# Cross attention of a decoder layer: two head pairs per step, shared query and value banks, and weight products in column and row tiles

## What was changed

A step of cross attention (`u`) now handles two head pairs: scores of both into banks 0 to 3, the transposes of the first older pair, the queries of the next two pairs into bank 6, the transposes of the second, and the values of two pairs into bank 7, which the output projection also uses. One copy takes out a bank with two pairs. The transposed probabilities have four places instead of two. The weight products run as pairs of 64-column or 64-row tiles side by side, their banks are emptied by VectorE and ScalarE both, and layer norm of the first six row tiles is moved ahead into that stage. Self attention no longer computes queries for a padded fifth batch, all 8 experts' weights load after the weight products (before, expert 0 came at the last batch of cross attention), and two weights are laid out by side on the host.

Of the diff, removed lines are left out where the code above shows them.

```diff
@@ -93,6 +92,11 @@
     return (issue or p < lag) and (after_first or p >= lag)
 
+def after(b, s, lag):
+
+    return not isinstance(b, int) or 4 * b + s >= lag
+
 def build(nc, a, out):
     ctx = ExitStack()
...
@@ -136,9 +140,12 @@
         wo = xn_flat[:, T:T + 2 * D].rearrange("p (g n) -> p g n", g=2)
         cT = aT_f = q_sb[:, 0:HP, :]
         qc = q_sb[:, HP:HP + 4, :]
+        last_turned = sb("last_turned", [P, 2, 2, N])
+        turned = [cpT[:, 0, :, :, :], cpT[:, 1, :, :, :], q_sb[:, HP + 4:H, :].rearrange("p (i k) n -> p i k n", i=2), last_turned[:, :, :, :]]
         cp_flat, cpT_flat = cp[:, :, :, :].rearrange("p a b n -> p (a b n)"), cpT[:, :, :, :, :].rearrange("p a b c n -> p (a b c n)")
         p_sb = cp_flat[:, 0:4 * 2 * 3 * P].rearrange("p (a b n) -> p a b n", a=4, b=2)
-        u_f, v_f = cp_flat[64:P, 0:H * P], cp_flat[:, H * P:H * P + H * DC]
+        u_f = cp_flat[:, 0:HP * P].rearrange("p (h n) -> p h n", h=HP)
+        v_f = cp_flat[:, HP * P:HP * P + H * DC].rearrange("p (i h n) -> p i h n", i=2, h=HP)
         qw_raw = cp_flat[:, 0:3 * HP * P].rearrange("p (s n) -> p s n", n=P)
         wkT = cp_flat[0:V, 3 * HP * P:3 * HP * P + H * LORA].rearrange("p (h n) -> p h n", h=H)
         wqn = cpT_flat[0:V, 0:H * P].rearrange("p (h n) -> p h n", h=H)
...
@@ -392,148 +396,175 @@
                 for p in range(HP):
                     self_step(b, p, True)
 
+            sides = [(i, slice(64 * i, 64 * i + 64)) for i in range(2)]
+
+            def fold_u(n):
+
+                for pair in range(4 * n, 4 * n + 4):
+                    for i, rows in sides:
+                        nc.tensor.matmul(bank[6 + n][rows, pair % 4 * P:(pair % 4 + 1) * P], wqr_a[:, 2 * pair + i, :],
+                                         wkcq_a[:, 2 * pair + i, :], start=pair % 4 == 0, stop=False, tile_position=(0, 64 * i))
+                for pair in range(4 * n, 4 * n + 4):
+                    for i, rows in sides:
+                        mm = nc.tensor.matmul(bank[6 + n][rows, pair % 4 * P:(pair % 4 + 1) * P], wqr_b[rows, pair, :],
+                                              wkcq_b[rows, pair, :], start=False, stop=pair % 4 == 3, tile_position=(64 * i, 64 * i))
+                mm.then_inc(s["fu_mm"], 1)
+
+            def fold_pairs(pairs, banks, weight, moving, sem):
+                for n, pair in enumerate(pairs):
+                    for i, rows in sides:
+                        mm = nc.tensor.matmul(bank[banks[n // 2]][rows, n % 2 * D:(n % 2 + 1) * D], weight(pair, i), moving[:, 2 * pair + i, :],
+                                              start=True, stop=True, tile_position=(0, 64 * i))
+                    if n % 2 == 1:
+                        mm.then_inc(s[sem], 1)
 
             pe.wait_ge(s["fold_in"], 128)
+            pe.wait_ge(s["q_rot_mul"], B * HP)
+            fold_u(0)
+            self_step(B, 0, False)
+            pe.wait_ge(s["q_abs"], B * HP)
+            fold_u(1)
+            self_step(B, 1, False)
+            self_step(B, 2, False)
+            for pair in range(HP):
+                if pair % 4 == 0:
+                    pe.wait_ge(s["fu_out"], pair // 4 + 1)
+                for i, rows in sides:
+                    mm = nc.tensor.matmul(bank[i][:, pair * DC:(pair + 1) * DC], u_f[rows, pair, :], wkrT[rows, pair, :],
+                                          start=True, stop=True, tile_position=(64 * i, 0))
+                    if pair == HP - 1:
+                        mm.then_inc(s["fv_mm"], 1)
+            of_wkckv = lambda pair, i: wkckv[:, 2 * pair + i, :]
+            of_v = lambda pair, i: v_f[:, i, pair, :]
+            fold_pairs(range(0, 4), (2, 3), of_wkckv, woT, "ff_mm")
+            self_step(B, 3, False)
+            pe.wait_ge(s["fv_out"], 2)
+            fold_pairs(range(0, 4), (6, 7), of_v, wq, "fa_mm")
+            fold_pairs(range(4, 8), (0, 1), of_wkckv, woT, "ff_mm")
+
+            pe.wait_ge(s["ctx_rope"], 2)
+            for half, dst, of in ((0, 4, ("p_out", 2 * B * HP)), (1, 2, ("ff_out", 1))):
+                pe.wait_ge(s[of[0]], of[1])
+                for t in range(4 * half, 4 * half + 4):
+                    mm = nc.tensor.transpose(bank[dst][:, t % 4 * P:(t % 4 + 1) * P],
+                                             kv2[:, t, :, :].rearrange("p a n -> p (a n)"), ident)
+                mm.then_inc(s["kvt_mm"], 1)
+            pe.wait_ge(s["ff_out"], 2)
             pe.wait_ge(s["x2_out"], B)
+            fold_pairs(range(4, 8), (3, 5), of_v, wq, "fa_mm")
+
+            pe.wait_ge(s["fa_out"], 2)
+            pe.wait_ge(s["ff_out"], 4)
+            transpose_rows(1, (6, 7, 0, 1))
+
+            for n, dst in enumerate((4, 2, 3, 5)):
+                if n == 0:
                     pe.wait_ge(s["kvt_out"], 2)
+                if n == 2:
+                    pe.wait_ge(s["fa_out"], 4)
+                for c in range(4):
+                    mm = nc.tensor.transpose(bank[dst][:, c * P:(c + 1) * P],
+                                             aT_f[:, 2 * n + c // 2, c % 2 * P:(c % 2 + 1) * P], ident)
+                mm.then_inc(s["fat_mm"], 1)
             pe.wait_ge(s["xt_out"], 8)
+            pe.wait_ge(s["fat_out"], 4)
+
+            def cross_queries(n):
+
+                need(pe, s["cq_out"], n)
+                for j in range(2):
+                    pair = (2 * n + j) % HP
+                    for k in range(KC):
+                        mm = nc.tensor.matmul(bank[6][:, j * N:(j + 1) * N], a_w[:, k, pair, :],
+                                              xnT[:, k, n // 4 * N:(n // 4 + 1) * N], start=k == 0, stop=k == KC - 1)
                 mm.then_inc(s["cq_mm"], 1)
 
+            def cross_scores(b, pair, j):
+                g = 4 * b + pair // 2
+                need(pe, s["cs_exp"], 4 * g - 2 + 2 * j)
+                for q in range(2):
+                    for i, rows in sides:
+                        mm = nc.tensor.matmul(bank[2 * j + i][:, q * N:(q + 1) * N], qc[rows, pair % 4, q * P:(q + 1) * P],
+                                              kvT[rows, b * N:(b + 1) * N], start=True, stop=True,
+                                              tile_position=(64 * i, 0))
+                        if q == 1:
+                            mm.then_inc(s["cs_mm"], 1)
+
+            def cross_turn(n, j):
+                pair = 2 * n + j
+                for i in range(2):
+                    pe.wait_ge(s["cs_norm"], 2 * pair + i + 1)
+                    need(pe, s[f"cp_out{i}"], pair)
+                    for c in range(4):
+                        mm = nc.tensor.transpose(bank[4 + i][:, c * P:(c + 1) * P],
+                                                 cp[:, pair % 4, i, c * P:(c + 1) * P], ident)
+                    mm.then_inc(s["cp_mm"], 1)
+
+            def cross_values(n):
+                for i in range(2):
+                    pe.wait_ge(s[f"cp_out{i}"], 2 * n + 2)
+                need(pe, s["c_out"], n)
+                for j in range(2):
+                    for k in range(2):
+                        for i, rows in sides:
+                            mm = nc.tensor.matmul(bank[7][rows, j * N:(j + 1) * N], kv2[:, 2 * (n // 4) + k, 0, :],
+                                                  turned[(2 * n + j) % 4][:, i, k, :],
+                                                  start=k == 0, stop=k == 1, tile_position=(0, 64 * i))
+                mm.then_inc(s["cpv_mm"], 1)
+
             def cross_project(b, pairs, dst):
 
+                pe.wait_ge(s["c_out"], 4 * b + pairs[-1] // 2 + 1)
                 for q in range(2):
                     for pair in pairs:
                         mm = nc.tensor.matmul(dst[q], cT[:, pair, q * P:(q + 1) * P], f_w[:, pair, :],
                                               start=pair == 0, stop=pair == HP - 1)
                 if HP - 1 in pairs:
                     mm.then_inc(s["co_mm"], 1)
 
+            def cross_step(b, u):
+                g = 4 * b + u
+                pe.wait_ge(s["cq_out"], g + 1)
+                for j in range(2):
+                    cross_scores(b, 2 * u + j, j)
+                if g >= 1:
+                    cross_turn(g - 1, 0)
+                if g + 1 < 4 * B:
+                    cross_queries(g + 1)
+                if u == 2 and b > 0:
+                    cross_project(b - 1, range(HP), [bank[7][:, q * D:(q + 1) * D] for q in range(2)])
+                if g >= 1:
+                    cross_turn(g - 1, 1)
+                if g >= 2:
+                    if u == 2:
+                        need(pe, s["x3_out"], b)
+                    cross_values(g - 2)
+
+            cross_queries(0)
             for b in range(B):
+                for u in range(4):
+                    cross_step(b, u)
+
+            halves = [bank[2 + q][:, 0:D] for q in range(2)]
+            cross_values(4 * B - 2)
+            cross_turn(4 * B - 1, 0)
+            pe.wait_ge(s["cs_exp"], 2 * B * HP)
+            cross_project(B - 1, range(0, 4), halves)
```

(243 more changed lines are left out.)

179 lines of the change are left out of this document (38 added, 141 removed).

## What the kernel has to compute

```python
x = x + self_attention(layernorm(x))
# cross attention, H = 16, K = 128, D_C = 64, D_CQ = 192, R = 64
q_hk  = (layernorm(x) @ Wq.T).reshape(b, s, H, K)
q_big = einsum('bshk,hkq->bshq', q_hk, w_kc_q)
q_r   = einsum('bshq,hqr->bhsr', q_big, W_qr)
k_r   = einsum('bld,hdr->bhlr', rope(ctx), W_kr)
attn  = softmax(einsum('bhsr,bhlr->bhsl', q_r, k_r))
ctx_c = einsum('bhsl,bld->bhsd', attn, rope(ctx))
x = x + einsum('bhsd,hkd->bshk', ctx_c, w_kc_kv).reshape(b, s, H * K) @ Wo.T
x = x + routed_experts(layernorm(x))       # top 2 of 8
```

## Baseline

| item | before |
|---|---|
| time, median of 3 runs (lowest to highest) | 518.87 us (513.23 to 524.09) |
| time of the profiled execution | 515.16 us |
| its span | 513.3 us |
| TensorE (PE) busy | 467.2 us (91%) |
| VectorE (DVE) busy | 334.2 us (65%) |
| ScalarE (ACT) busy | 288.6 us (56%) |
| mean granted clock of TensorE | 0.956 of full |
| exponentials of cross attention (L1088) | x128, mean 472 ns |
| maxima of cross attention (L774) | x64, mean 686 ns |

### Profiler output for the unedited kernel

The page is one execution under the profiler, slowest core; times in us unless marked ns, Lnnn a source line. Parts: engine busy times, 40 slices in busy tenths (PEclk is TensorE's granted clock), DMA queues, the critical chain, the costliest instruction groups (busy, mean ns, idle before and its releaser), DMA issues.

```text
span 513.3 us, 10641 instructions
## 1 busy us (share of the span) xinstructions
PE 467.2 (91%) x3372; PEld 357.3 (70%) x3373; DVE 334.2 (65%) x933; ACT 288.6 (56%) x880; POOL 96.3 (19%) x102
## 2 busy tenths in 40 slices
PE   5989999999998999799999999999843999999991
PEld 5457788788876577567777776777632788888871
DVE  3858777777777204487658658747666677878760
ACT  3157776876667227567547647646322657575740
POOL 3811211121111000000000000000022245454432
PEclk9999999999999979899999999999955999999996
DMA  8960000000000002980000000002210032323231
GB/s 312 349 267 3 1 1 3 3 1 1 1 1 1 1 0 77 429 356 1 2 21 1 1 20 1 1 20 106 88 34 21 22 51 51 51 51 51 51 43 20
DMA packets 10101, 32.34 MB, mean 63 GB/s; under 512 B 1392, under 2 KB 6896, under 8 KB 8320
## 3 DMA queue, kind: packets, MB, share of 16 engines
q1 hardware_dynamic: 6224, 26.59, 13.6%
q0 software_dynamic: 3840, 5.25, 6.2%
HBM read 26.85 MB, written 4.98 MB: 62 GB/s over the span
## 4 chain that ended last, share of the span: by engine, by line
PE 82%; DVE 7%; ACT 4%; DMA 3%; issue 2%; POOL 0%; SPq 0%; POOLq 0%; ACTq 0%; DVEq 0%
PE bank L583 11%; PE bank L325 9%; PE bank L490 7%; PE bank L464 7%; PE bank L512 6%; PE bank L603 6%; PE bank L476 6%; PE bank L342 6%; PE bank L502 5%; PE bank L370 2%; PE bank L311 2%; PE bank L312 2%; PE bank L592 2%; DMA out<-y_sb,put_row 1%; PE bank L288 1%
## 5 line engine op out<-in xcount | busy, mean ns | idle before, releaser
L1088 ACT ACTIVATE cp<-bank,s_neg 128x256 f32<-128x256 f32 x128 | 58.9, 472 | 37.0 <-DVE s_neg L774 36.8
L917 DVE TENSOR_TENSOR w_part<-moe_w,w_part 128x1024 fp32r<-128x1024 f32 x40 | 48.8, 1221 | 23.8 <-ACT w_part L1134 23.8
L583 PE MATMUL bank<-w_part,xgT 128*128 128x512 f32 x240 | 61.8, 407 | 0.9 <-DVE xgT L931 0.9
L1029 ACT ACTIVATE cp<-bank,s_neg 128x128 f32<-128x128 f32 (+1 forms) x128 | 52.1, 423 | 2.4 <-DVE s_neg L735 2.3
L583 PEld LDWEIGHTS bank<-w_part,xgT 128*128 128x128 f32 x240 | 44.8, 193 | 10.3 <-DVE xgT L931 1.3
L1134 ACT CAST w_part<-moe_w 128x1024 fp32r x40 | 41.6, 1042 | 14.5 <-issue 12.7
L774 DVE TENSOR_REDUCE s_neg<-bank 128x2 f32<-128x512 f32 x64 | 41.2, 686 | 12.7 <-PE bank L490 10.6
L1219 POOL TENSOR_TENSOR q_sb<-q_sb,work 128x256 f32<-128x256 f32 x34 | 24.7, 726 | 114.4 <-DVE work L714 114.4
L490 PE MATMUL bank<-kvT,q_sb 64*128 64x256 f32 x256 | 37.1, 409 | 4.2 <-ACT cp L1088 4.2
L464 PE MATMUL bank<-xnT,xn 128*128 128x256 f32 x136 | 39.0, 412 | 0.9 <-ACT xn L1057 0.9
L1236 POOL CAST vals<-gw 128x16 bf16<-128x16 f32 x3 | 0.8, 272 | 207.3 <-DVE gw L848 207.2
(11 more groups left out here) (174 smaller groups left out, 974.9 us busy)
## 6 DMA issues: line engine op xcount, KB each, us to landing
moe_w<-in_moe SPq DMA_DIRECT2D x8, 1536.0 KB, 14.2
wq<-in_wq SPq DMA_DIRECT2D x1, 2048.0 KB, 18.1
woT<-in_woT SPq DMA_DIRECT2D x1, 2048.0 KB, 23.1
x_sb<-in_x SPq DMA_DIRECT2D x1, 1024.0 KB, 5.0
cp<-in_wq_rot SPq DMA_DIRECT2D x1, 1024.0 KB, 8.6
wkcq_a<-in_wkcq_a SPq DMA_DIRECT2D x1, 1024.0 KB, 11.6
out<-x_sb SPq DMA_DIRECT2D x4, 256.0 KB, 2.2
xn_dram<-xn SPq DMA_DIRECT2D x4, 256.0 KB, 3.2
```

Source lines behind the costliest of these rows:

```text
L583: mm = nc.tensor.matmul(bank[5 * j + i][:, :], xgT[:, px, k, :], w_part[:, j, pw, cols], start=k == n == 0, stop=k == KC - 1 and n == 2)
L917: nc.vector.tensor_tensor(w_part[:, j, 1, cols], moe_w[:, bass.ds(e, 1), cols].rearrange("p a n -> p (a n)"), w_part[:, j, 0, cols].bitcas ...
L1029: mm = nc.scalar.activation(p_sb[:, p % 4, i, blk], bank[2 * (p % 2) + i][:, blk], ACT.Exp, bias=s_neg[:, p, k:k + 1], accum_out=s_sum[:, ...
L1088: mm = nc.scalar.activation(cp[:, p % 4, i, q * N:(q + 1) * N], bank[i][:, q * N:(q + 1) * N], ACT.Exp, bias=s_neg[:, p, k:k + 1], accum_o ...
```

## On the chip

Change in run time: -4.1%.

The changed kernel takes 495.05 us, the median of 4 runs (494.74 to 495.54), against 517.54 us (513.23 to 524.09) for the kernel before; the ratio is 0.9593 with a 95% interval of 0.9527 to 0.9659. It compares fast runs alone, without one slow run of the kernel before (524.09 us), and so is not the quotient of the two medians. The profiled execution took 495.17 us with a span of 493.4 us, 19.9 us less than before.

The account below looks back on a forecast made before the run. The prediction took TensorE to set the pace in steady cross attention. It summed 8 - 4 + 6 + 3 to about 13 us saved, giving 506 us, with a range of 496 to 516.

Parts of the forecast that it names:

- the one between the stages: Between the two attentions: 2.5 us from half-height records side by side, similar from products before, perhaps 1 more; 6 us saved.
- a similar amount: Products before the 32 half-height records between the stages: expected to save about as much as those records' 2.5 us.
- The price of a change of tiling: TensorE in cross attention: about 0.17 us per change; three instead of six per two pairs saves 0.5 us per unit.
- The wait that the shared bank brings: Cross attention: next values wait for VectorE's copy of second transposes and residual addition, some 1.4 us, three times, 4 us lost.
- Fill and tail: Cross attention: starting the pipeline in larger units, and its tail, may give 3 us.
- 8 - 4 + 3 us: Cross attention terms: 8 saved by fewer tiling changes over 16 units, 4 lost to projection-bank waits, 3 from pipeline start and tail.
- The way to a slower kernel: Cross attention: VectorE/ScalarE loop with handoffs sets 8.6 us units, costing 9 us; with waits, near 531 us; slower by over 2%: 0.08.

## Review

### Why the prediction got the direction and mis-sized the gain

The main cause of the outcome is that the first two of the four weight products between the two attentions run as pairs of tiles side by side, with equal tile shapes one after another, and that TensorE's clock no longer falls to half in the second and third. That stretch is 12.4 us shorter, of 19.9 us in the span; cross attention gave the other 7.5. With the sides issued apart and the shapes alternating again in the changed kernel, and all else kept, the fall of the clock came back too, the stretch grew by 13.6 us, and the kernel took 508.0 us instead of 495.05.

- Direction: faster was forecast at 506 us, 13 us less than the 518.87 us of the table, within 496 to 516. The kernel came to 495.05 us, 1 us below that range; the ratio of 0.9593, taken of 518.87 us, gives 497.8 us, a gain of 21 us and just inside it.
- The term that was mis-sized is the one between the stages. The forecast took 2.5 us for the second product, "a similar amount" for the first, and 1 us more, for dropped padding queries and shared copies: 6 us in all. It measured 12.4, of which the four products make 12.2, so little is left for the last item; no run took it by itself. The first product was never read from the trace: it took 11.53 us before and 4.08 after, a saving of 7.5 us, where 2.5 were supposed. Grouping its parts alone, in the kernel before, saved 3.4 us; the other 4.1 came with the two tiles side by side (and with the parts in fewer, larger groups).
- The second product saved 3.0 us, near the 2.5 forecast, but partly by luck, as the clock gave some of it. Before, its records started 0.112 us apart up to 184.4 us and 0.213 apart behind that, where the granted clock was 0.5; at 0.112 throughout, its 32 records would take some 3.6 us and not 4.97 (an estimate from these starts). So about 1.3 us were the clock, and 1.7, from 3.6 to 1.93, the tiles side by side. The third product lost 2.2 us to the same fall (5.62 us beside 3.45 for the fourth, of equal records). These 3.5 us were in no term of the sum. The third and fourth products had their tiles side by side already before, and apart from the clock they gained nothing: 7.36 us after, beside 6.90 for two at full clock.
- The price of a change of tiling, about 0.17 us, held. Two more changes per unit cost 0.35 us, and 12 more in a weight product 0.15 us each. The unit fell by 0.60 us to 7.43, a little more than the 0.5 forecast, 9.6 us over 16 units instead of 8.
- The wait that the shared bank brings was forecast as 1.4 us, three times. It measured 1.36, and with the addition moved ahead of the copy the kernel took 490.04 us.
- Fill and tail were put at 3 us. What is left of the 7.5 us after the units (9.6), the wait (-4.1) and the shorter projection (three times 0.19) is 1.5 us. The kernel before had the clock at 0.61 for a part of its fill, between 212 and 216 us, and two groups of records there took 3.8 us instead of 2.1. That alone would account for it; the shares were not separated further. Cross attention as a whole, 8 - 4 + 3 us in the forecast, gave 7.5.
- The way to a slower kernel, a loop of VectorE and ScalarE at 8.6 us a unit, did not come about: the chain stays on TensorE through the unit, and 0.35 us that two more changes of tiling added to TensorE's unit showed up as a longer unit. The parts that the forecast gave for that loop add up to 7.47 us and not to over 7.5, and in a unit of the changed kernel (251.7 to 258.7 us) ScalarE was idle for 1.2 and 0.45 us.

### What to carry to other kernels

Read every product that a change touches from the trace before sizing it: one that was guessed here carried the largest share. Where tiles use half of the array, issue two of different halves as neighbours and keep equal tile shapes together; here these two were worth at least 3.3 and 1.8 us when taken away singly, and 13.6 us together, of which 4.8 were a fall of TensorE's clock. Look first whether the tiles are neighbours already, as in the third and fourth products here. Where a shared bank makes TensorE wait for a reader, look at the reader's order first: one moved block was worth 4 us.

### What the runs showed of the hardware that was not expected

TensorE's granted clock fell to half in a stretch in which TensorE did not wait. In the kernel before, TensorE was busy for the whole of the 12 us from 172 to 184 us, mostly with half-width products one after another, and then the clock read 0.61 and 0.50 (0.50 is 1.2 GHz of 2.4) until it rose again near 191 us. With the parts grouped in the kernel before it fell in the same way (0.74 and 0.57 from 180 to 190 us), after TensorE had been busy throughout from 170 to 182 us. It also fell with both orders undone in the changed kernel (0.76, 0.50 and 0.72 from 175 to 190 us), but there near 177.6 us, where TensorE had waited for 1.1 of the 2 us from 176 to 178. In the changed kernel, and with either order undone alone, it stayed at 1.00 through the same products. A busy share near 100% in the profile is thus no sign that the clock holds. The fall went with the longest forms of the first product (8.1 to 11.5 us, against 4.1 to 6.0), but what exactly brings it on was not settled.

TensorE also overlapped records of two halves of the array that were not issued as neighbours. With eight records of one side ahead of eight of the other, records started 0.109 us apart where one side ran alone, but 0.055 us apart on average for some seven of them around the change of sides.
